# Two blocks joined into one, with the context's work reordered and interleaved with the attention

## The diff under test

The preparing function becomes a class `Context` whose steps form one more stream, `p`, in the order strings of the single block that is left; the barrier and the return of semaphores are gone. The groups are taken as pair 0, pair 1, own tokens, pair 2, pair 3, memory. Each one is normalised before the next one's moments are taken, the rows of all keys and of the own tokens are projected before any values, and ScalarE still takes the roots. The first scores wait for two pairs of keys and values, the queries and the masks; the second tile's for all. The values and key transposes of pairs 2 and 3 and the memory's products stand among the first tile's attention. The expansion of the look-up weights starts within the context's steps, the order of loads and of the other streams is new, and the attention's late steps are emitted at once instead of one per unit. Attention has memory of its own; the feed-forward's overlaps the context's, so its first step waits for the context's end. Some semaphores are merged.

```diff
-def give_back_semaphores(nc, free):
-    nc.clear_and_free_semaphores([n for n in sorted(free) if n not in nc.free_semaphores])
-    nc.all_engine_barrier()
...
-def prepare(nc, io, mem, g, ps):
...
-            moments(GROUP[0])
-            moments(GROUP[1])
-            normalise(0, GROUP[0])
-            normalise(1, GROUP[1])
-            moments(GROUP[2])
-            sums(0)
-            normalise(2, GROUP[2])
-            units(0)
...
+class Context:
...
+    def await_ready(self, engine, t):
+        engine.wait_ge(self.kT_taken, self.PAIRS if t else 2)
+        engine.wait_ge(self.v_taken, self.PAIRS if t else 2)
+        if t == 0:
+            engine.wait_ge(self.qT_taken, GROUPS)
+            engine.wait_ge(self.masks_ready, 3)
+    def await_all(self, engine):
+        engine.wait_ge(self.kT_taken, self.PAIRS)
+        engine.wait_ge(self.v_taken, self.PAIRS)
+        engine.wait_ge(self.memory_by_act, 8)
+        engine.wait_ge(self.memory_by_dve, 4)
+        engine.wait_ge(self.lambda_step, 5)
...
+    def dve_normalise(self, dve, i):
+        dve.wait_ge(self.rstd_ready, i + 1)
+        for j in range(2):
+            out, n = self.norm_own[:, j, :] if i == self.OWN else self.tile(i, j), 2 * i + j
+            dve.tensor_scalar(out, self.tile(i, j), self.mean_var[:, n, 0:1], self.rstd[:, n:n + 1], ALU.subtract, ALU.mult)\
+               .then_inc(self.normed, 1)
+    def pe_rows(self, pe, i):
+        pe.wait_ge(self.norm_T_ready, i + 1)
+        if i == 0:
+            pe.wait_ge(self.w_loaded["wk"], DMA)
+        elif i == self.OWN:
+            pe.wait_ge(self.w_loaded["wq"], DMA)
+            pe.wait_ge(self.unit_done, self.units_before(0))
+        self.project(pe, self.ROWS_BANK[i], i, self.w["q" if i == self.OWN else "k"]).then_inc(self.rows_full, 1)
+    def pe_values(self, pe, i):
+        p = self.pair(i)
+        pe.wait_ge(self.norm_T_ready, i + 1)
+        if p == 0:
+            pe.wait_ge(self.w_loaded["wv"], DMA)
+        elif p >= 2:
+            pe.wait_ge(self.v_taken, p)
+        self.project(pe, self.V_BANK[p], i, self.w["v"]).then_inc(self.v_full, 1)
+    def act_squares(self, act, i):
+        act.wait_ge(self.rows_full, i + 1)
+        if i >= 2:
+            act.wait_ge(self.sumsq_ready, i - 1)
+        act.activation(self.square[:, i % 2, :], self.ps[:, self.ROWS_BANK[i], :], ACT.Square).then_inc(self.square_ready, 1)
+    def dve_sums(self, dve, i):
+        dve.wait_ge(self.square_ready, i + 1)
+        dve.reduce_sum(self.sumsq[:, i, :], self.square[:, i % 2, :].rearrange("p (a r) -> p a r", r=HALF), AX.X)\
+           .then_inc(self.sumsq_ready, 1)
+    def act_root(self, act, i):
+        act.wait_ge(self.sumsq_ready, i + 1)
+        act.activation(self.root[:, i, :], self.sumsq[:, i, :], ACT.Sqrt, bias=self.rms_eps[:, :], scale=1.0 / HALF)\
+           .then_inc(self.root_ready, 1)
+    def dve_units(self, dve, i):
+        dve.wait_ge(self.root_ready, i + 1)
+        dve.reciprocal(self.rroot[:, i, :], self.root[:, i, :]).then_inc(self.rroot_ready, 1)
+        dve.wait_ge(self.rroot_ready, i + 1)
+        if i != self.OWN:
+            p = self.pair(i)
+            if p >= 2:
+                dve.wait_ge(self.unit_turned, p - 1)
+            halves = lambda a: a.rearrange("p (a r) -> p a r", r=HALF)
+            dve.tensor_tensor(halves(self.unit[:, p % 2, :]), halves(self.ps[:, self.ROWS_BANK[i], :]),
+                              self.rroot[:, i, :].unsqueeze(2).to_broadcast([P, self.SQUARES, HALF]), ALU.mult)\
+               .then_inc(self.unit_done, 1)
...
 INTERLEAVED = {
     "pe":
-        "a*20 x0 a x0 a x0*4 a*2 x0*2 a x0 a*2 x0 a*2 r0 a r0*2 a r0 a r0*2 x1*10 r1*6 r0*10 r1*10 r0*10 r1*10 r0*6 x0*2 r1*6 "
-        "x0 x1 x0 x1 x0*3 x1 x0 x1 x0 x1*5",
+        "p*16 a p*2 a*4 p a p*2 a*4 p*2 a p*2 a p a p a p*2 a*5 x0 a*2 x0 a x0*2 a x0*4 a*2 x0 a*2 x0 a*2 r0 a r0*2 a r0 a r0*2 "
+        "x1*10 r1*6 r0*10 r1*10 r0*10 r1*10 r0*6 x0*2 r1*6 x0 x1*2 x0*2 x1 x0*4 x1*6",
     "act":
-        "a*2 l a*2 l*3 a*3 l*4 a*3 l*2 a l*2 x0 a*2 x0*2 l*4 x0*2 a*2 l*4 a x0 a r0 a l*2 r0*2 l r0 x1 r0*2 l x1*2 r0*4 x1*2 "
-        "r0*4 x1 r0*4 r1*2 r0*7 r1*4 r0*2 l*2 r1*2 r0 r1 r0 r1 l*2 r0*2 r1*4 r0*4 r1*4 r0*4 r1*5 r0 r1*2 r0*3 r1*2 r0*2 r1 r0 "
-        "r1*3 r0*4 r1*4 r0*2 r1*4 r0*2 r1*4 r0*2 r1*5 r0 r1*2 r0*3 r1*2 r0*2 r1*4 r0*2 r1*4 r0*4 r1*4 r0*5 r1 r0*2 r1*3 r0*2 "
-        "r1*9 x0*4 x1*4",
+        "p*22 a*2 p*2 a*2 l*4 p*2 a p a*2 p*2 l*2 a l*2 p*2 a p*2 a l*2 a l*2 x0 a*2 x0*2 l*2 x0 l*2 x0 a*2 l*4 a x0 a r0 a r0 "
+        "l r0*2 l x1 r0*2 l*2 x1*2 r0*3 x1*2 r0*5 x1 r0*4 r1*2 r0*7 r1*4 r0 l*2 r0 r1*2 r0 r1 r0 r1 l*2 r0*2 r1*4 r0*4 r1*4 "
+        "r0*4 r1*5 r0 r1*2 r0*3 r1*2 r0*2 r1 r0 r1*3 r0*4 r1*4 r0*2 r1*4 r0 r1*4 r0*3 r1*5 r0 r1*2 r0*3 r1*2 r0*2 r1*4 r0*2 "
+        "r1*4 r0*4 r1*4 r0*5 r1*2 r0*2 r1*2 r0*2 r1*9 x0*4 x1*4",
     "dve":
-        "l*4 a l*4 a l*4 a x0*2 l*3 x0 l x0 a l x0 l x0 l*2 x0*3 l*3 a l r0*2 a x1 r0 x1 r0*7 l x1*2 r0*4 x1 r0 x1 r0 x1*2 r0*2 "
-        "x1 r0*4 l*2 r0*6 l r1 r0 r1*9 r0*2 r1 r0 r1*2 r0 r1*3 r0*4 r1 r0*2 r1*5 r0*6 r1*6 r0*6 r1 l r0*6 r1*2 r0 r1*8 l r1*6 "
-        "r0*2 r1*6 r0*2 r1*6 r0*6 r1 r0*6 r1*10 r0*6 r1*6 r0*6 r1*6 r0 r1*7 l x0*3 x1 x0 x1*2 x0*3 x1*4",
+        "p*14 l p*4 l p*4 l p*2 l*3 p a l*4 a p*2 a l*4 x0*2 l*3 x0 l a x0*2 l x0 l*3 x0*3 l*3 a l r0*2 a x1 r0 x1 r0*7 l x1 r0 "
+        "x1 r0*2 x1*2 r0*3 x1*2 r0*2 x1 r0*4 l r0*6 l r1 r0 l r1*9 r0*3 r1*3 r0 r1*3 r0*6 r1*6 r0*6 r1*6 r0*6 r1 l r0*6 r1*2 r0 "
+        "r1*8 l r1*6 r0*2 r1*6 r0*2 r1*6 r0*6 r1 l r0*6 r1*10 r0*6 r1*6 r0*6 r1*6 r0 r1*7 x0*3 x1*2 x0 x1 x0*3 x1*4",
     "pool":
-        "l*11 x0 l*7 x0 l*5 x1 l r0*4 x1 r0*4 r1*4 l*3 r0*2 r1*2 r0*2 r1*2 l r0*4 r1*8 r0*4 r1*2 r0*2 r1*2 r0*2 r1*4 x0 x1",
+        "p*5 l*8 p l*10 x0 l*8 x0 l*2 x1 l*4 r0*4 x1 r0*4 r1*4 r0*2 l*3 r1*2 r0*2 r1*2 l r0*4 r1*8 r0*4 r1*2 r0*2 r1*2 r0*2 "
+        "r1*4 x0 x1",
 }
+
+
+CONTEXT_ORDER = {
+    "pe":
+        "turn 0, rows 0, turn 1, rows 1, turn 2, rows 2, turn 3, turn_keys 0, rows 3, turn 4, rows 4, turn_keys 1, values 0, "
+        "turn_queries 0, turn_queries 1, values 1, values 3, turn_keys 3, values 4, turn_keys 4, turn 5, memory 0, "
+        "memory 1, memory 2, memory 3, memory 4, memory 5, memory 6, memory 7",
+    "act":
+        "turned 0, squares 0, turned 1, root 0, squares 1, turned 2, root 1, squares 2, turned 3, root 2, squares 3, turned 4, "
+        "root 3, turn_keys 0, squares 4, root 4, turn_keys 1, values 0, turn_queries 0, turn_queries 1, values 1, exps 0, "
+        "values 3, turn_keys 3, values 4, turn_keys 4, turned 5, memory 0, memory 1, memory 4, memory 5, memory 6, memory 7",
+    "dve":
+        "moments 0, normalise 0, moments 1, normalise 1, moments 2, normalise 2, sums 0, units 0, moments 3, sums 1, normalise 3, units 1, "
+        "sums 2, moments 4, units 2, normalise 4, sums 3, masks 0, lambda_sums 0, units 3, sums 4, units 4, lambda 0, moments 5, "
+        "normalise 5, memory 2, memory 3",
+    "pool":
+        "rstd 0, rstd 1, rstd 2, rstd 3, rstd 4, rstd 5",
+}
...
             yield from values(*units[i - 1])
-            if late:
+            while late:
                 yield from late.pop(0)
...
-    stages = Memory(nc, mem.at)
-    stages.limit = nc.sbuf_usable_end
-    free = set(nc.free_semaphores)
-    prepare(nc, io, mem, g, ps)
-    give_back_semaphores(nc, free)
-    main_stages(nc, io, stages, stages, second, g, ps, out)
+    attention = Memory(nc, mem.at)
+    work_at = mem.at + ATTENTION_BYTES
+    attention.limit = work_at
+    context, work = Memory(nc, work_at), Memory(nc, work_at)
+    context.limit = work.limit = nc.sbuf_usable_end
+    main_stages(nc, io, attention, context, work, second, g, ps, out)
```

More of the change, by code:

```diff
@@ L49 @@
 LUT = 16
+ATTENTION_BYTES = 25 * 1024 + 128
 TILE_BANKS = ((5, 6, 7), (4, 0, 1, 2, 3))
@@ L525, in __init__ @@
         sem = nc.alloc_semaphore
-        self.idx_zeroed, self.table_loaded, self.delta_ready = sem("idx_zeroed"), sem("lut_table_loaded"), sem("lut_delta_ready")
+        self.table_loaded, self.delta_ready = sem("lut_table_loaded"), sem("lut_delta_ready")
         self.gate_loaded, self.up_loaded, self.down_loaded = sem("gate_idx_loaded"), sem("up_idx_loaded"), sem("down_idx_loaded")
@@ L537, in leaf_of, with zero @@
         return self.leaf[k][:, :] if k else self.out[:, n * self.PIECE:(n + 1) * self.PIECE]
-    def zero(self, pool):
-        pool.memset(self.idx[:, self.ALL - C:], 0).then_inc(self.idx_zeroed, 1)
+    def zero(self, pool, filled):
+        pool.memset(self.idx[:, self.ALL - C:], 0).then_inc(filled, 1)
     def load_table(self, sp, io):
@@ L549, in load_inputs, with load_outputs @@
                      io[name].rearrange("(k p) n -> p k n", p=P)).then_inc(loaded, DMA)
-    def load_outputs(self, sp, io):
+    def load_outputs(self, sp, io, filled):
         full = HID1 // P * P
@@ L555, in load_outputs @@
           .then_inc(self.down_loaded, DMA)
```

(170 more changed lines are left out.)

634 lines of the change are left out of this document (275 added, 359 removed).

## The program it belongs to

```python
def _L0_attn_ref(x, wq, wk, wv, wo, lq1, lk1, lq2, lk2):   # differential attention, 8 heads, halves of 16
    q, k, v = x @ wq.T, x @ wk.T, x @ wv.T                 # reshaped to heads
    q1, q2, k1, k2 = (_rms_norm(a) for a in halves(q, k))  # per head and half
    y = _causal_attn(q1, k1, v) - lambda_full * _causal_attn(q2, k2, v)
    return y @ wo.T * (1.0 - LAMBDA_INIT)

def _L1_attn_ref(hidden, memory, Wq, Wk, Wv, Wo, ...):     # 8 heads of 128, 256 memory rows, 3 steps
    Q, mn = layernorm(hidden) @ Wq.T, layernorm(memory)
    K, V = mn @ Wk.T, mn @ Wv.T
    for _ in range(3):
        w = entmax15(xi @ K.T * exp(log_beta)); xi = w @ V
    return xi @ Wo.T

x = x + _L0_attn_ref(_layernorm(x), ...)
x = x + silu(norm(x) @ w_gate.T) * (norm(x) @ w_up.T) @ w_down.T
x = x + _L1_attn_ref(_layernorm(x), memory, ...)
x = x + the same form of feed-forward on norm(x), with weights lut[gate_idx], lut[up_idx], lut[down_idx]
```

## The kernel as it stood

| | us |
|---|---|
| median of 3 runs | 279.76 (279.46 to 280.96) |
| profiled execution | 280.34 |
| its span, slowest core | 278.5 (others from 271.1) |

### Its profile

How to read it: one execution, slowest core, us unless ns; L and a number is a source line. 1 busy time by engine, 2 the same in 40 slices (tenths; PEclk the granted TensorE clock), 3 DMA queues, 4 the chain that set the end, 5 groups by cost and what they waited for, 6 DMA issues and landing times.

```text
span 278.5 us, 4203 instructions; the slowest of 8 cores (271.1 to 278.5 us)
## 1 busy us (share of the span) xinstructions
PE 204.1 (73%) x1422; PEld 167.9 (60%) x1422; DVE 194.7 (70%) x512; ACT 183.2 (66%) x379; POOL 66.5 (24%) x172
## 2 busy tenths in 40 slices
PE   7699994976999989795899100887617800899996
PEld 7578853644469759594888000866407700899884
DVE  1466686265839779898898999698996999660311
ACT  2145483356377963796579999788888899982110
POOL 5411280404050450522310243412111112120100
PEclk9799996567699999999599755797965965699999
DMA  5659943600000000000000000000000000000000
GB/s 140 175 178 313 315 166 102 204 2 0 0 2 0 2 0 4 0 2 0 1 0 1 0 0 0 2 0 2 2 0 0 0 0 1 2 1 0 2 19 19
DMA packets 9061, 11.57 MB, mean 42 GB/s; under 512 B 1824, under 2 KB 7504, under 8 KB 9040
## 3 DMA queue, kind: packets, MB, share of 16 engines
q1 hardware_dynamic: 7504, 10.45, 11.8%
q10 hardware_dynamic: 1536, 0.86, 1.2%
HBM read 11.04 MB, written 0.26 MB: 41 GB/s over the span
## 4 chain that ended last, share of the span: by engine, by line
PE 33%; DVE 26%; ACT 16%; POOL 6%; issue 3%; DVEq 0%
DVE r_stats L1110 11%; ACT r_over L1091 10%; PE banks L704 5%; PE banks L674 4%; PE banks L848 4%; PE banks L1040 4%; PE banks L1160 3%; PE banks L871 3%; DVE r_top L1065 3%; PE banks L1056 3%; DVE lut_leaf L611 3%; PE banks L941 2%; DVE idx L611 2%; POOL r_nt L1151 2%; ACT probs L687 1%
## 5 line engine op out<-in xcount | busy, mean ns | idle before, releaser
L1091 ACT ACTIVATE r_over<-r_scores,r_nt 128x256 f32<-128x256 f32 x180 | 74.8, 505 | 17.0 <-POOL r_nt L1151 15.0
L1110 DVE BATCH_NORM_STATS2 r_stats<-r_over 128x6 f32<-128x512 f32 x72 | 47.0, 688 | 10.5 <-ACT r_over L1091 9.1
L1160 PE MATMUL banks<-ident,r_over 128*128 128x128 f32 x96 | 17.4, 349 | 43.2 <-ACT r_over L1091 41.3
L1160 PEld LDWEIGHTS banks<-ident,r_over 128*128 128x128 f32 x96 | 14.9, 181 | 45.7 <-issue 42.8
L687 ACT ACTIVATE probs<-banks 128x1792 f32<-128x1792 f32 (+2 forms) x12 | 17.4, 1450 | 18.8 <-PE banks L678 13.7
L1056 PE MATMUL banks<-r_K,r_xi 128*128 128x256 f32 x96 | 23.0, 386 | 6.9 <-ACT r_scores L1081 4.5
L1138 POOL TENSOR_TENSOR r_s_sq<-r_s 128x8 f32<-128x8 f32 x24 | 4.8, 198 | 93.8 <-DVE r_s L1122 93.8
L1040 PE MATMUL banks<-r_scores,r_V 128*128 128x128 f32 x192 | 25.4, 294 | 0.9 <-ACT r_scores L1166 0.9
L1040 PEld LDWEIGHTS banks<-r_scores,r_V 128*128 128x128 f32 x192 | 24.8, 212 | 1.5 <-ACT r_scores L1166 1.2
L1056 PEld LDWEIGHTS banks<-r_K,r_xi 128*128 128x128 f32 x96 | 17.4, 190 | 10.8 <-issue 5.3
L704 PE MATMUL banks<-probs,V 128*64 128x256 f32 (+3 forms) x192 | 22.8, 391 | 0.0
(11 more groups left out here) (140 smaller groups left out, 381.6 us busy)
## 6 DMA issues: line engine op xcount, KB each, us to landing
x_ctx<-in_x_ctx SPq DMA_DIRECT2D x4, 256.0 KB, 7.3
w_gate<-in_w_gate SPq DMA_DIRECT2D x1, 1024.0 KB, 11.6
w_up<-in_w_up SPq DMA_DIRECT2D x1, 1024.0 KB, 13.1
w_down<-in_w_down SPq DMA_DIRECT2D x1, 1024.0 KB, 15.7
r_wq<-in_Wq SPq DMA_DIRECT2D x1, 1024.0 KB, 6.8
r_wo<-in_Wo SPq DMA_DIRECT2D x1, 1024.0 KB, 10.8
idx<-in_gate_idx SPq DMA_DIRECT2D x1, 688.0 KB, 17.1
idx<-in_up_idx SPq DMA_DIRECT2D x1, 688.0 KB, 10.3
```

Source lines behind the costliest of these rows:

```text
L1091: act.activation(self.over[:, h, :], self.S[:, h, :], ACT.Relu, bias=self.vec["nt"][:, h:h + 1]).then_inc(self.act_relu, 1)
L1110: dve.bn_stats(self.stats[:, h:h + 2, :].rearrange("p a b -> p (a b)"), over[:, h:h + 2, :].rearrange("p a b -> p b a")).then_inc(self.sta ...
L1160: last = pe.transpose(self.ps[:, self.bank(*use), (h % 2 * MC + c) * P:(h % 2 * MC + c + 1) * P], self.over[:, h, c * P:(c + 1) * P], self ...
```

## On the chip

Run time went down by 3.7%.

| | us |
|---|---|
| before | 279.61 median (276.94 to 280.96) |
| changed | 267.97 median (266.33 to 269.76) |
| ratio | 0.9625, 95% interval 0.9565 to 0.9684 |
| span of the slowest core, before and changed | 278.5 and 268.0 |

The account below looks back on a forecast made before the run. Until the barrier the kernel was taken as bound by an engine-to-engine relay, one pair of context tiles at a time; 11 us earlier first scores less 3 us for moved work gave 8 us, so 271.5 us, range 265.0 to 278.0.

Parts of the forecast that it names:

- the sum, 8 us: Whole kernel: 11 us from earlier first scores minus 3 us charged for moved work, 11 - 3 = 8 us gained.
- First scores 11 us earlier, at 33 us: Start of attention: rows first and no barrier bring first scores from 44.08 to near 33 us, barrier's 1 to 2 included.
- The moved work charged with 3 us: First tile's attention: about 12 us of TensorE work moves beside it, partly free in idle time; charged 3 us.
- The shift carried to the end: From 80 us on: no slack to gain more, but the ordered queues should carry the 8 us shift to the end.
- The way to a slower end: Fixed engine orders: rows at lower clock, exponentials behind evictions, look-up work pushed behind 80 us; end 283 us, slower 0.09.

## Review

### Why the prediction was right, with its terms mis-sized

I forecast 271.5 us, between 265 and 278; the kernel took 267.97 instead of 279.61. The direction held, and so did the mechanism for the start; the charge for the moved work had the wrong sign. The main cause of the 11.6 us is overlap: about 12 us of TensorE work (value projections and key transposes of the second half of the context, the memory's keys and values) went from ahead of the attention to beside it, and cost nothing there: on the slowest cores the first scores came 8.0 us earlier and the attention took no longer. With all of that work put back ahead of the attention, in the one block without a barrier and with the rows still first, the kernel took 285.27 us, against 281.03 for the kernel before; the first scores then started at 45 to 51 us instead of 31 to 37. The barrier's removal and the new order of rows alone therefore brought nothing. That the sum, 8 us, came near the 10.6 us between the slowest cores is in part luck: the start brought 3.0 us less than its term, the attention 7.9 us more, and 2.3 us were lost behind it.

**First scores 11 us earlier, at 33 us: too much.** On the slowest cores they came at 36.08 us after 44.08, 8.0 us earlier; the estimate missed a wait. On the five cores where that wait was at most 1.1 us they came at 30.8 to 34.7 us, near the estimate. The difference of the look-up table stands on VectorE ahead of the queries' unit rows. Its load, 8 KB, is issued at 7.23 us, behind nine others of the same queue, and landed 16.3 us later; VectorE waited 2.44 us for it. The next key rows then ran at half clock, 3.65 us instead of 1.89. With that step alone moved behind the attention's masks on VectorE, all cores had these rows in 1.99 us, and seven had their first scores by 32.9 us; on core 0 a wait of 3.95 us for the look-up indices took its place, so that no gain in time is shown (267.83 us beside 267.97). The page "DMA: Bandwidth & Descriptors" of the Trainium skill, section "Queues, rings and completion order", says that each DMA engine takes the descriptors of a ring in order. The small load that landed 16.3 us after its issue, behind nine others, agrees with that.

**The moved work charged with 3 us: the sign was wrong on the slow cores.** From first scores to last values the kernel before took 57.5 to 57.9 us on the four cores whose granted clock was 0.87 to 0.91 between 40 and 80 us, and 62.7 to 62.9 us on the four at 0.70. The changed kernel takes 57.9 to 58.2 us on all eight, at 1.00. So the work was free on the first four, and on the others about 4.9 us came on top. I had read the clock of 0.71 and 0.67 between 40 and 60 us as a mark of idle time to be shared; I should have read it as matmuls at half clock that more work beside them would speed up. Ninety-six idle transposes put beside the attention of the kernel before raised that clock to 0.90 to 0.98 and took 3.2 us off the stretch on a core that had been slow, but the kernel showed no gain (283.11 us with a wide spread, beside 281.03). That the clock gives 4.9 us on the slow cores is thus read from the traces; no run changed the clock alone. One execution of the kernel before bears it out: with a mean granted clock of 0.869 to 0.887 on all eight cores it took 275.3 us, where the six others of its set, each with a core at 0.847 to 0.852, took 278.9 to 281.7 us.

**The shift carried to the end: held on most cores.** From the retrieval's first scores to the end, every core before took 167.5 to 167.7 us, and the changed kernel 167.5 to 169.9. On the core that now ends last 2.3 us were given back; its mean granted clock there is 0.83, as on the slowest core before, and the cause stays open. So 8.0 + 4.9 - 2.3 = 10.6 us, to within rounding the difference of the two spans (278.5 and 268.0).

**The way to a slower end** that I had named was that fixed queues would hold things up. Part of it showed in this kernel: key rows at half clock on three cores. Look-up work was not pushed into the dense stretch: VectorE's busy time from 80 to 100 us stayed, 16.57 us before and 16.68 now. A hold-up of another kind showed in a variant: with only one late step of the attention emitted per unit, VectorE waited 9.56 us for the first tile's output projection with look-up steps behind it, ready for most of that time, and the kernel took 278.09 us. With four of those look-up steps put ahead of the wait it took 270.25, beside 269.37 for the changed kernel. The order in which late steps are emitted is thus no cause of the gain that the runs can tell (0.9 us, within their spread); that VectorE's string fits it is a condition.

### What to carry to other kernels

Work that only a later stage needs, such as a memory's keys and values, belongs beside the first latency-bound stage rather than ahead of it: in this kernel it kept the first scores waiting for 14.2 us when it stood ahead of them, against 0.7 us, and it did not lengthen the attention beside which it then ran. Where every engine has a fixed order, each wait has to be looked at for ready work behind it; a table's load of 8 KB held up the queries' rows for 2.44 us, and one addition held up VectorE for 9.56 us. When all cores run the same program, compare them first: the slowest sets the time, and two classes of one stretch (57.5 and 62.8 us, at a clock of 0.87 and 0.70) suggest what the clock costs before any experiment.

### What the runs showed of the hardware

In the kernel before, the same program ran the same stretch of 40 to 80 us at a mean granted clock of 0.70 on four cores and at 0.87 to 0.91 on the other four. Core 3 was at the lower level (0.50 of full speed) from 44.1 to 54.3 us, again from 57.8 to 64.6 and from 68.0 to 74.8 us; core 0 only from 44.0 to 50.8 us. On core 3, at 0.67 from 44 to 80 us, no idle time of TensorE ahead of a matmul between 44 and 75 us was longer than 1.84 us. The page "TensorE: Matmul & The Clock Gate" of the Trainium skill, section "Why this matters for your kernels", advises against long idle gaps between bursts of matmuls. On core 3 the clock fell to its lower level twice in that stretch, at 57.8 and 68.0 us, without such a gap ahead of it. Core 0 had gaps of up to 1.78 us and stayed at 1.00 from 50.8 to 80 us, so the length of the gaps does not tell the two classes apart, and what does stays open. With the moved work in that stretch all eight cores had 1.00.
